# Six part products in 96 rows, and turned tiles moved out of PSUM two banks at a time

### What does this kernel compute?

```python
# stage 1, for each of 8 sequences, with that sequence's expert weights
h = gelu(x @ Wi_b + bi_b);  o = h @ Wo_b + bo_b
x = layernorm(o + x) * g_b + be_b
# stage 2: 8 sequences x 16 heads, S = 512, head size 16
x = _ln(x) * (1 + scale) + shift
q, k, v = heads(x @ Wq + bq), heads(x @ Wk + bk), heads(x @ Wv + bv)
scores = einsum('bhqd,bhkd->bhqk', q / 4, k) + attention_bias      # bias 8x16x512x512 f32
scores = where(src_mask, -inf, scores)
probs  = softmax(scores)
ctx    = einsum('bhqk,bhkd->bhqd', probs, v)
# stage 3
x = x + ctx @ Wo + bo
return x + _gelu2((_ln(x) * g2 + beta2) @ W1 + b1) @ W2 + b2
```

### What does the change do?

The products of the middle with the last part, both ways, are left out: six remain, ordered so that each part of q and of k still is written by one store for each half. The contraction has 96 rows, and what is stored and loaded of q and k is three quarters of before. From tile 26 on two turned tiles lie in two neighbouring banks, and one instruction of 128x1024 elements moves both, on ScalarE for one pair and on VectorE for the next. Between tiles 15 and 18 the bank of the products with v serves as one more bank.

```diff
-TERMS = [(0, 0), (0, 1), (0, 2), (1, 0), (1, 1), (1, 2), (2, 0), (2, 1)]
-NP3 = len(TERMS)
+Q_AT = (slice(0, 3), slice(3, 6, 2), slice(4, 5))
+K_AT = (slice(2, 5), slice(0, 6, 5), slice(1, 2))
+NP3 = 6
 KR = HD * NP3
-NB, NP, NS, EARLY, MORE = 5, 8, 3, 5, 21
+NB, NP, NS, EARLY, MORE = 5, 8, 3, 5, 15
-ALONE, BY_PE = 25, 6
+ALONE, BY_PE = 26, 6
 def turned_bank(n):
-    return n % 3 if n < MORE else (n - MORE - 1) % 4
-def turned_depth(n):
-    return 3 if n < MORE else 4
+    return n % 3 if n < MORE else 3 if n == MORE else (0, 1, 3, 4)[n % 4]
+def turned_before(n):
+    return n - 3 if n < MORE or n == MORE + 3 else -1 if n in (MORE, MORE + 4) else n - 4
+def in_pairs(n):
+    return n >= ALONE
 def evac_on_act(n):
-    return n < ALONE or n % 2 == 0
+    return n < ALONE or n // 2 % 2 == 0
 def evacs(n):
-    a = sum(evac_on_act(i) for i in range(n + 1))
-    return a, n + 1 - a
+    ops = [i for i in range(N) if not in_pairs(i) or i % 2]
+    done = ops[:next(k for k, i in enumerate(ops) if i >= n) + 1]
+    a = sum(evac_on_act(i) for i in done)
+    return a, len(done) - a
-            psT = [psum(st, f"psT{i}", [128, NT, 128]) for i in range(3)]
+            psT01 = psum(st, "psT01", [128, 2, NT, 128])
             psV = psum(st, "psV", [128, 512])
-            psT.append(psum(st, "psT3", [128, NT, 128]))
+            psT34 = psum(st, "psT34", [128, 2, NT, 128])
+            psT = [psT01[:, 0, :, :], psT01[:, 1, :, :], psV[:, :].rearrange("p (k q) -> p k q", q=128), psT34[:, 0, :, :], psT34[:, 1, :, :]]
@@ sync: store_part
-                g = slice(a, NP3, 3) if n else slice(3 * a, min(3 * a + 3, NP3))
+                g = (K_AT if n else Q_AT)[a]
@@ tensor: turn_p
-                if n >= turned_depth(n):
-                    a, v = evacs(n - turned_depth(n))
+                if turned_before(n) >= 0:
+                    a, v = evacs(turned_before(n))
@@ scalar: evac, attention
-                copy(pt[u % NP][:, :, t * 128:(t + 1) * 128], psT[turned_bank(n)][:, :, :], a_ev)
+                if in_pairs(n):
+                    copy(pt[u % NP][:, :, (t - 1) * 128:(t + 1) * 128].rearrange("p k (t q) -> p t k q", q=128), (psT01, psT34)[n // 2 % 2][:, :, :, :], a_ev)
+                else:
+                    copy(pt[u % NP][:, :, t * 128:(t + 1) * 128], psT[turned_bank(n)], a_ev)
-                if 0 <= n - LAG < N and evac_on_act(n - LAG):
+                if 0 <= n - LAG < N and evac_on_act(n - LAG) and (not in_pairs(n - LAG) or n % 2):
@@ vector: evac, attention
-                e.tensor_copy(pt[u % NP][:, :, t * 128:(t + 1) * 128], psT[turned_bank(n)][:, :, :]).then_inc(v_ev, 1)
+                e.tensor_copy(pt[u % NP][:, :, (t - 1) * 128:(t + 1) * 128].rearrange("p k (t q) -> p t k q", q=128), (psT01, psT34)[n // 2 % 2][:, :, :, :]).then_inc(v_ev, 1)
+                    P.wait_ge(a_ev, MORE)
                     e.memset(psV[:, :], 0.0).then_inc(v_vz, 1)
-                if 0 <= n - LAG < N and not evac_on_act(n - LAG):
+                if 0 <= n - LAG < N and not evac_on_act(n - LAG) and n % 2:
                     evac(n - LAG)
```

### What did one profiled run look like?

The page is one execution under the profiler, slowest core; times in us unless marked ns, Lnnn a source line. Parts: engine busy times, 40 slices in busy tenths (PEclk is TensorE's granted clock), DMA queues, the critical chain, the costliest instruction groups (busy, mean ns, idle before and its releaser), DMA issues.

```text
span 1008.3 us, 19654 instructions
## 1 busy us (share of the span) xinstructions
PE 984.2 (98%) x6746; PEld 735.4 (73%) x6746; DVE 840.8 (83%) x1984; ACT 749.6 (74%) x1234; POOL 690.6 (68%) x365
## 2 busy tenths in 40 slices
PE   8999999999899999999999999999999899999998
PEld 7879988999565565656656565656666699999898
DVE  6699999997968999999999999999999655555653
ACT  7754576546689999999999999999999544444444
POOL 2666766764257988989989899998988744444210
PEclk9999999999999999999999999999999999999999
DMA  8748778879999999999999999999999522221001
GB/s 276 273 132 295 259 253 302 311 249 332 368 300 406 387 390 377 384 390 360 392 367 362 370 354 395 374 352 365 348 354 272 140 86 67 75 75 42 22 22 42
DMA packets 141412, 275.26 MB, mean 273 GB/s; under 512 B 19954, under 2 KB 76018, under 8 KB 141186
## 3 DMA queue, kind: packets, MB, share of 16 engines
q1 hardware_dynamic: 140882, 273.93, 76.9%
q10 hardware_dynamic: 432, 0.07, 0.0%
HBM read 222.03 MB, written 51.92 MB: 272 GB/s over the span
## 4 chain that ended last, share of the span: by engine, by line
PE 85%; DVE 5%; ACT 4%; DMA 4%; issue 1%; SPq 1%; POOL 0%; DVEq 0%; ACTq 0%; POOLq 0%
PE psT L734 20%; PE psH L618 17%; PE psO L618 16%; PE psV L747 11%; PE psS L723 11%; PE psQ L618 4%; DMA t_ks<-sc_qk 3%; PE psS L721 2%; PE psA L618 2%; DVE t_y L1104 1%; ACT t_chf L1021 1%; ACT t_cTh L846 1%; SPq L280 1%; PE psX L771 1%; DMA t_wi_f<-in_L_cond_Wi 1%
## 5 line engine op out<-in xcount | busy, mean ns | idle before, releaser
L1507 POOL TENSOR_TENSOR t_bt<-t_bt,t_mb 128x1024 f32<-128x1024 f32 x198 | 418.7, 2149 | 49.7 <-DMA t_bt<-in_fside_Bx16xSxS 49.4
L1288 DVE CUSTOM_DVE_ANT_0 t_bt<-psS,t_bt 128x512 f32<-128x512 f32 x512 | 338.1, 686 | 30.5 <-PE psS L723 29.3
L956 ACT ACTIVATE t_bt<-t_bt,t_nm 128x512 f32<-128x512 f32 x512 | 346.0, 721 | 4.5 <-DVE t_nm L1288 4.5
L734 PE MATMUL psT<-t_idf,t_bt 128*128 128x128 f32 x2048 | 308.9, 273 | 1.1 <-ACT t_bt L956 0.9
L734 PEld LDWEIGHTS psT<-t_idf,t_bt 128*128 128x128 f32 x2048 | 249.8, 141 | 67.5 <-ACT t_bt L956 19.2
L723 PE MATMUL psS<-t_ks,t_qs 128*128 128x512 bf16 x512 | 195.1, 381 | 4.4 <-DMA t_ks<-sc_qk 4.2
L846 ACT ACTIVATE t_pt<-psT 128x512 f32<-128x512 f32 x268 | 159.6, 596 | 25.0 <-PE psT L734 24.4
L1298 DVE COPY t_pt<-psT 128x512 f32<-128x512 f32 x244 | 167.3, 686 | 2.6 <-PE psT L734 2.6
L747 PE MATMUL psV<-t_pt,t_vs 128*17 128x512 f32 x1024 | 134.2, 598 | 0.0
L723 PEld LDWEIGHTS psS<-t_ks,t_qs 128*128 128x128 bf16 x512 | 49.9, 98 | 91.3 <-DVE t_nm L1288 83.4
L883 ACT ACTIVATE psH<-psH,t_bi 128x512 f32<-128x512 f32 x64 | 42.4, 662 | 71.6 <-PE psH L618 68.4
(11 more groups left out here) (185 smaller groups left out, 1951.3 us busy)
## 6 DMA issues: line engine op xcount, KB each, us to landing
t_bt<-in_fside_Bx16xSxS SPq DMA_DIRECT2D x256, 512.0 KB, 7.3
sc_qk<-t_parts SPq DMA_DIRECT2D x64, 384.0 KB, 6.6
t_qs<-sc_qk SPq DMA_DIRECT2D x64, 256.0 KB, 6.0
t_ks<-sc_qk SPq DMA_DIRECT2D x64, 256.0 KB, 7.1
t_wo_f<-in_L_cond_Wo SPq DMA_DIRECT2D x8, 1024.0 KB, 6.0
sc_qk<-t_parts SPq DMA_DIRECT2D x32, 256.0 KB, 8.0
t_wi_f<-in_L_cond_Wi SPq DMA_DIRECT2D x7, 1024.0 KB, 8.3
sc_v<-t_v SPq DMA_DIRECT2D x8, 544.0 KB, 8.4
```

The costliest lines, as they stand in the source:

```text
L734: ins = e.transpose(psT[turned_bank(n)][:, kk, :], bt[u % NB][:, t, kk * 128:(kk + 1) * 128], idf[:, :])
L956: e.activation(p, p, ACT.Exp, bias=nm[:, n % NR:n % NR + 1], scale=-1.0).then_inc(a_exp, 1)
L1288: e.tensor_tensor_reduce(bt[u % NB][:, t, :], s, bt[u % NB][:, t, :], -1.0, 3.0e38, ALU.add, ALU.min, nm[:, n % NR:n % NR + 1]).then_inc(v ...
L1507: e.tensor_tensor(bt[u % NB][:, hs, :], bt[u % NB][:, hs, :], mb[b % 2][:, hs, :], ALU.add).then_inc(g_M, 1)
```

### What were the times without the change?

| | |
|---|---|
| median of the timed runs | 1008.79 us |
| span of the profiled execution | 1008.3 us |
| that execution's granted TensorE clock | 9 of 9 tenths in all 40 slices |
| busy: TensorE, its weight loads | 984.2, 735.4 us |
| busy: VectorE, ScalarE, GpSimd | 840.8, 749.6, 690.6 us |
| moved by DMA | 275.26 MB (read from HBM 222.03, written 51.92) |

### Faster or slower?

Slower: a run takes 4.1% more time than it did.

| | before | after |
|---|---|---|
| median of the timed runs | 1008.74 us (5 runs) | 1048.9 us (1046.87 to 1056.63, 5 runs) |
| span of the profiled execution | 1008.3 us | 1045.9 us |
| mean granted TensorE clock | 1.000 | 0.987 |
| moved by DMA | 275.26 MB | 258.45 MB |

The ratio is 1.0406, 95% interval 1.0366 to 1.0446: slower by 4.1%, with 6% fewer bytes moved.

A forecast was written before the change was run, and what follows sets the result against it. The prediction held the attention bound by VectorE, ScalarE, GpSimd and the DMA engines together, none alone. It took 1008.8 - 7 (attention) - 1.5 (its start), about 1000, and predicted 1000.5 us, likely between 989 and 1010.

The forecast's parts named there:

- the 4.5% of bytes that go: Attention, DMA queue: a quarter of the q and k loads, 5.0 of 111.4 MB in 300 us, goes.
- the 8.5 us: Whole kernel: the 7 us from the attention and 1.5 us from its start, taken off 1008.8 us.
- fixed cost: Attention moves: 0.07 us on VectorE and 0.04 on ScalarE, paid once instead of twice for each pair.
- the start: Start of the attention, where loads of parts also fall: 1 to 2 us gained, 1.5 in the sum.
- its 7 us: Attention: shortens by about 1 to 2%, about 7 us, if DMA relief lets the bias arrive earlier.
- the relief of the fullest engine and of the queue: Attention: 1.0% less work for ScalarE and 4.5% fewer bytes for the DMA queue.
- no engine alone bounds the stretch: Attention: VectorE 95.8%, ScalarE 97.0%, GpSimd 91.6%, DMA share 1.00; time falls only where all get less.
- The rival named: Attention: pair moves make engines wait, 0.1 us in some 120 groups, 12 us, giving 1020 us; slower by over 0.2%: 0.14.

### Why was the prediction wrong?

**The main cause.** q and k are loaded into 96 rows of SBUF instead of 128, and that makes the DMA engines, which were already full, slower for what they move meanwhile: 331 GB/s instead of 373 between 400 and 700 us, at a share of 1.02. The full change took 1048.9 us. With the six products alone the kernel took 1054.7 us, and with eight products stored as before and only six loaded, into 96 rows, 1052.2 us; with the pairs of moves alone it took 1011.8 us, against 1009.9 for the kernel before. The kernel without the 96-row load is near the old time, and all three with it, the full change among them, are 4 to 5% above. The matmul over 96 rows isn't to blame: where nothing waits, TensorE takes 0.65 us from one tile's scores to the next with 96 rows and with 128.

**The step that failed.** The prediction took the 4.5% of bytes that go as relief for the DMA engines, and so reckoned the queue's load in bytes. Measured, the bytes for a tile fell from 0.369 to 0.352 MB (111.9 MB over 303 tiles, 99.2 MB over 282), and the rate fell by 11%; 0.953 over 0.887 is 1.074, the 7.4% by which a tile became longer. Of two facts that it had at hand, one was read (the DMA share of 1.00) and one not used: a load's form changes from 128 to 96 rows, and nothing in the profile before had priced that form. Where a resource has a share of 1.00, a new form of its work is a risk of its own and wants a rival and a chance.

**What the byte relief would have been worth.** For loads that keep their form it is real. With a quarter of the loads of q and k dropped, all still in 128 rows, the kernel took 1005.4 us, 6.4 less than with the pairs alone (1011.8) and 4.5 less than the kernel before (1009.9), about half of the 8.5 us that the prediction had for relief, fixed cost and the start together. Its working was loose here: it called its 7 us a mean of the relief of the fullest engine and of the queue, but the mean of 1.0% and 4.5% of 480 us is 13 us. It also said that no engine alone bounds the stretch and gave no share for TensorE, which was busy for 99.8 of 100 us; the 6.4 us gained with TensorE's work unchanged fit what it said.

**The pairs.** The fixed cost saved, which the prediction put at 0.07 us on VectorE and 0.04 on ScalarE, was sized well. The kernel with the pairs alone has in its timeline (start, duration):

```profile
551.26 1.22 DVE L1309 COPY t_pt<-psT 128x1024 f32<-128x1024 f32 x1
...
552.39 0.68 DVE L1299 CUSTOM_DVE_ANT_0 t_bt<-psS,t_bt 128x512 f32<-128x512 f32 x1
552.45 1.02 ACT L854 ACTIVATE t_pt<-psT 128x1024 f32<-128x1024 f32 x1
...
553.36 2.56 ACT L964 ACTIVATE t_bt<-t_bt,t_nm 128x512 f32<-128x512 f32 x4
```

From one start to the next a move of 1024 takes VectorE 1.13 us and ScalarE 0.91, against two of 0.60 and two of 0.48 before. But it bought nothing: the kernel with the pairs alone took 1.0021 times as long as the kernel before. The likely reason, not tried by itself, is that TensorE, busy for 99% of 500 to 600 us in both kernels, saves nothing, and that the bias arrives hardly sooner: GpSimd's wait for it was 20.7 us against 22.9. In the code of the change, the bank of the products with v holds turned tiles 2, 5, 8, 11 and 14, and not some between tiles 15 and 18, as the description of the change has it.

**The rival named.** The prediction named one way to end slower: VectorE's moves of 1.1 us hold two banks and make the engines wait for each other, which would give 1020 us. It had the sign and not the mechanism. The kernel with the pairs alone took 1011.8 us against 1009.9, so they cost about 2 us, by the interval 4 at the most.

**How slow loads become idle engines.** TensorE now stands for q and k, up to 4.0 us at a time, and all others stand behind it. Such a place in the full change, in its timeline (start, duration, idle time before and what ended it):

```profile
549.82 0.38 PE L732 MATMUL psS<-t_ks,t_qs 96*128 96x512 bf16 x1 [1.81 <-DMA t_ks<-sc_qk]
...
551.63 1.91 PE L756 MATMUL psV<-t_pt,t_vs 128*17 128x512 f32 x8
...
554.12 0.69 DVE L1300 CUSTOM_DVE_ANT_0 t_bt<-psS,t_bt 128x512 f32<-128x512 f32 x1 [2.53 <-PE psS L732]
```

and the windows around it (stretch, then busy us and instructions of PE, PEld, DVE, ACT and POOL, then clock, DMA share and GB/s):

```profile
547.00:550.50 3.50, 1.69 (x15) 1.33 (x13) 2.71 (x6) 2.11 (x4) 3.50 (x2) 1.00 1.02 303
550.50:554.00 3.50, 3.50 (x17) 1.21 (x15) 1.09 (x4) 2.03 (x3) 3.50 (x3) 0.53 1.04 412
```

TensorE was busy for 1.69 of 3.50 us, and behind that the granted clock is 0.53, nearly all of it at the lower level of 1.2 GHz; the products with v take 1.91 us where they take 1.05 at 2.4 GHz. The trace has eight such stretches in the attention and just behind it, 27 us in all. At half speed they can lose 14 us at the most, so the clock accounts for about a third of the 40 us at the most. It follows the slow loads here; it wasn't tried alone.

**Why 96 rows are slow.** Shown is that loads which don't fill 128 rows in one DMA slow the packets of other loads while they are under way. Three in four packets of 2048 bytes are those of q and k, so the bias packets of 4096 bytes can be sorted by their neighbours: those with no 2048-byte packet starting within 0.5 us of them, and those where at least 60% of the packets within 0.5 us have 2048 bytes. Mean time of a bias packet between 400 and 700 us:

| kernel | no such neighbour | mostly such neighbours |
|---|---|---|
| before (128 rows) | 170 ns | 169 ns |
| pairs alone (128 rows) | 170 ns | 171 ns |
| full change (96 rows) | 173 ns | 244 ns |
| pairs alone, each load of q or k as two of 64 rows | 177 ns | 237 ns |
| pairs alone, four products loaded, into 64 rows | 192 ns | 274 ns |

With all 128 rows filled and all bytes moved, but each load issued as two of 64 rows, the kernel took 1108.2 us, 96 more than with whole loads. So unused rows aren't needed for the slowness. The likely mechanism, which is not shown, is that a load's rows are dealt to the 16 engines by its number of rows, so that in other forms several engines write the same part of SBUF at once, and the bias packets that go there wait with them. The Trainium skill bears on this: by its page "DMA: Bandwidth & Descriptors", section "The descriptor swizzle", in a load of 128 rows each engine writes the rows of one SBUF port alone, and by the section "Why a DMA increments its semaphore by 16 and not by 1" a 96-row load is still split over 16 engines. The traces agree with the 16: dropping 32 loads of q and k takes 512 packets of four bytes away, 16 for each; cutting 128 loads in two adds 2048, again 16 for each; and with 96 rows there are as many as with 128 (13298). An even split would leave six rows for each engine, an estimate. By the port table of the Trainium skill's page "SBUF — State Buffer", section "Door 1: The DMA port swizzle", four neighbouring rows share a port, so six rows of one engine can't stay within one, if they are dealt in order. By the same table rows 0 to 3 and 32 to 35 are one port, so with 64 rows, four to an engine by the same estimate, two engines would meet at each port. The ports themselves no run here shows, and whether twice the number of DMAs adds to the 96 us of the two halves wasn't tried.

### What carries over to other kernels?

Where the DMA share is 1.00, price a change of loads by bytes only if the loads keep their number of rows; a load of 128 rows that became one of 96, or two of 64, slowed the packets of other tensors beside it (244 and 237 ns instead of 170). Better to save whole loads, as the kernel with three of four loads did, which gained 6.4 us. And where all engines were busy for more than 90%, a saving on two of them was worth nothing by itself (1011.8 us against 1009.9): look at who stays full.

### What did the runs show of the hardware?

- A load of q and k into 128 rows in one DMA: 91 ns for a 2048-byte packet; into 96 rows 116 to 120 ns; in two DMAs of 64 rows 120 ns, with the bias packets at 189 to 196 ns instead of 170 in all of these.
- A bf16 matmul over 64 rows between transposes over 128 rows cost TensorE 0.25 us more for a tile, that is for one such matmul and its four transposes (0.90 against 0.65 us), one over 96 rows nothing. The Trainium skill has, on the page "TensorEngine Tiling (Array Packing)", section "Key Properties", that changing the tiling mode drains TensorE; the 0.25 us of the 64-row run would fit that, if 64 rows select another mode and 96 don't, which no run here shows.
- A move of 1024 elements from two neighbouring PSUM banks in one instruction took 1.13 us on VectorE and 0.91 on ScalarE, start to start, against 0.60 and 0.48 for each of two moves of 512.
